# One wait for free rows per part of four units, in place of one per unit, ahead of the gathers of a graph network's second pass

## The chip, the cores and the metric

The kernel runs on one core of a Trainium2 chip. The metric is the device time of one execution in microseconds (us). The engines are called as in the profile: PE (matrix products), DVE (elementwise on vectors), ACT (ScalarE), POOL (GpSimd), SP (issues transfers). A "q" behind a name (SPq) marks the engine's instruction queue, for instance a transfer that it issues.

## What is computed

Two message passing layers on a graph of 12,500 nodes with 160 features each and 200,000 edges, sorted by target. The change lies in the second layer. Cut to what matters:

```
h = silu(edge_attr_16 @ Wfc1 / 4)
w = h @ Wfc2 / 8                       # 192 weights for each edge
f = x @ Wl1                            # a table with a row of 160 for each node
e0, e1 = f[src]                        # gathered for each edge
mid0 = w0 * e0 * sh0
mid1 = w3 * einsum('eum,em->eu', e1, sh1) / sqrt(3)
mid2 = w1[:, :, None] * e0[:, :, None] * sh1[:, None, :]
mid3 = w2[:, :, None] * e1 * sh0
sums = segment_sum(concat(mid0, mid1, mid2, mid3), dst)    # 384 for each node
...
x = layernorm(x + sc + alpha * conv)   # from the means over each node's edges
```

## The kernel before

The kernel is one program of stages: prepare tables (`prepare`), first layer over the edges (`edges`, `softmax`, `reduce_values`), per-node work (`middle`), second layer over the edges (`edges1`), per-node end (`final`). All of the change is in `edges1`, in the POOL engine's function `fetch`.

`edges1` walks a staircase. The 200,704 padded edges are 392 **units** of 512 edges (four tiles of 128). The nodes are 98 blocks of 128. A **step** handles one unit for one block of targets; a unit whose edges belong to several blocks has several steps, and there are 492 steps, walked from the last edge to the first. In each step:

- SP issues five transfers: three for the basis of the edge attributes (`load_basis`, line 249), one for the harmonics `y` (line 1983) and one for the targets `dst` (line 1985). They go into rings of 4 steps. SP issues those of a step when the step four before has been used: it waits for `hid`, for `weighted` and for `near`.
- PE makes the hidden layer three steps ahead and the radial weights two steps ahead (lines 2047 and 2060), then adds up the step's messages with a one-hot matrix (line 2071).
- ACT scales the weights by the harmonics (lines 2101 and 2104), two steps ahead, for which it waits for the `y` and `dst` of that step, and makes the one-hot matrix.
- DVE makes the messages (lines 2171 and 2172, eight instructions that each add one to the semaphore `product`) and adds PE's sums to the running ones (line 2213, once a step). Before it reads the gathered rows of a unit it waits for `landed` to reach the unit's number.

POOL gathers the rows of `f` for the edges: four gathers of 128 rows (line 2012) for a unit. The rows lie in a ring `rows_of_units` of 32 units. POOL works by **parts** of four units, `fetch(part, place, first)`; there are 98 parts. The first eight fill the ring and wait for nothing; then a loop of eleven rounds of eight parts, and two more parts. In these 90 parts POOL must not overwrite rows that DVE still reads: `until_back` holds for each unit the number of steps after which it is no longer needed, and POOL loads that number into a register and waits for `product` to reach it times 8. `tell` waits until a unit's gathers have landed and adds one to `landed`; the unit's number follows one unit later, and for the last unit of a part in the next part. `copy` (line 1998) copies the source numbers of the next part. `issued` is a semaphore that POOL increments after its waits.

Of the kernel before, what the change touches and what calls it, by code (L numbers as in the profile page):

```python
# [35 lines left out]
RING = 4  # L36
# [1830 lines left out]
def edges1(nc, idx_d, y_d, rbf_d, table, unit_row, slot_row, b128, keep, until_row, sources, sources_in, w1, iota, room, sums_d, issued):  # L1867


    steps = b128.shape[1]  # L1870
# [5 lines left out]
    UNITS = PARTS * RING  # L1876
    with ExitStack() as ctx:
        def sb(n, shape, dt=F32):
            return ctx.enter_context(nc.sbuf_tensor(f"f_{n}", shape, dt))

        def sem(n):
            return ctx.enter_context(nc.semaphore(f"f_{n}"))
# [7 lines left out]
        def of_room(at, *shape):  # L1890
# [8 lines left out]
        until_back = sb("until_back", list(until_row.shape), I32)  # L1899
# [25 lines left out]
        hid, silu, radial, weighted, product, hot, multiplied, added, copied, landed = (  # L1925
            sem(n) for n in ("hid", "silu", "radial", "weighted", "product", "hot", "multiplied", "added", "copied",
                             "landed"))
        near = sem("near")
        PRODUCT = 8
# [33 lines left out]
        @block.sync  # L1963
        def _(sp):
            sp.dma_start(w_1[:], w1["Wfc1"]).then_inc(weights, 16)
            for half in range(2):
                into = w_2[half * CS:(half + 1) * CS]
                for at, source, n in ((W0, 0, CS), (W2, 2 * CS, CV), (W1, CS, CS), (W3, 2 * CS + CV, CV)):
                    sp.dma_start(into[:, at:at + n], w1["Wfc2"][:, source:source + n]).then_inc(weights, 16)
            sp.wait_ge(parted, 5)  # L1970
            stack_weight(sp, parts_1, stack_1, stacked)

            sp.wait_ge(turned_round, 6)

            def units(s):
                return numbers(nc, ENGINE.SP, unit_back, s, groups - 1)

            def body(s, r, i, unit):
                at = sp.snap(unit * GROUP)
                wait(sp, hid, s - (RING - 1))  # L1980
                load_basis(sp, rbf[:, r, :], rbf_d, at, rbf_in[r])
                wait(sp, weighted, s - (RING - 1))
                sp.dma_start(y[:, r], y_d[unit]).then_inc(attrs_in[r], 16)
                wait(sp, near, (s - (RING - 1)) * 2)
                sp.dma_start(dst[:, r, :], idx_d[unit][:, T:2 * T]).then_inc(attrs_in[r], 16)

            numbered_rounds(sp, units, body)

        @block.gpsimd
        def _(pool):  # L1990
            pool.wait_ge(sources_in, 16)

            def tell(r, part):
                pool.wait_ge(gathered[r], (part + 1) * 16 * T)
                pool.sem_inc(landed, 1)

            def copy(u, place):
                nc.gpsimd.tensor_copy(src[:, place, :],
                                      sources[:, bass.ds((groups - RING - u) * T, RING * T)]).then_inc(copied, 1)

            def fetch(part, place, first, last=False):
                u = part * RING
                pool.wait_ge(copied, part + 1)
                pool.sem_inc(issued, 1)
                for r in range(RING):
                    if not first:
                        until = pool.value_load(until_back[0:1, bass.ds(u - UNITS + r, 1)], min_val=1, max_val=steps)
                        pool.wait_ge(product, until * PRODUCT)
                        pool.sem_inc(issued, 1)
                    for t in range(T):  # L2010
                        at = (RING - 1 - r) * T + t
                        pool.indirect_dma_start(  # L2012
                            out=rows_of_units[:, (place * RING + r) * T + t, :], out_offset=None, in_=table,
                            in_offset=bass.IndirectOffsetOnAxis(ap=src[:, place, at:at + 1], axis=0),
                        ).then_inc(gathered[r], 16)
                    if r >= 1:
                        tell(r - 1, part)
                    elif not first or place:
                        tell(RING - 1, part - 1)
                    if r == 1 and not last:  # L2020
                        copy(u + RING, (place + 1) % PARTS)

            parts = groups // RING
            turns = parts // PARTS
            copy(0, 0)
            for place in range(PARTS):
                fetch(place, place, True)
            pool.wait_ge(turned_round, 6)
            with pool.Fori(1, turns) as turn:
                for place in range(PARTS):  # L2030
                    fetch(turn * PARTS + place, place, False)
            for part in range(turns * PARTS, parts):
                fetch(part, part % PARTS, False, part == parts - 1)
            tell(RING - 1, parts - 1)
# [504 lines left out]
```

## Time and profile before

| | |
|---|---|
| three executions | 11390.80, 11401.02, 11430.68 us, median 11401.02 |
| profiled execution | 11390.8 us |
| its span, first to last instruction | 11389.0 us |
| granted PE clock, mean | 0.787 |
| busy share PE, DVE, ACT, POOL | 71%, 60%, 45%, 44% |
| gathers of line 2012 | 1568, first at 7937.8 us, last at 11092.5 us |
| additions of line 2213 | 491, first at 8096.1 us, last at 11229.8 us |

The span runs from the first to the last instruction. Times in the rows are counted from its start. In a row of a stretch's table the busy time of an engine comes first and, in brackets, how many of its instructions fell into the stretch, then the granted PE clock, the busy share of the DMA engines and their GB/s. In a timeline, square brackets hold how long the engine had been idle before the instruction and what ended that ("issue": nothing that the profile shows).

### The profile page before, as it was taken

The page shows a single profiled execution, that of the slowest core. Times are in us where ns is not written, and L with a number is a line of the kernel's source. Part 1 is how long each engine was busy: PE and PEld are TensorE (multiplying, and loading weights), DVE is VectorE, ACT ScalarE, POOL GpSimd, SP SyncE. Part 2 cuts the span into 40 slices and gives each one's busy share as a digit, 9 for nine tenths or more (in the row PEclk, how much of TensorE's full clock was granted, in tenths as well). Part 3 has the DMA queues.
Part 4 walks back from the last instruction along what each step waited for, and adds up shares of the span by engine and source line. Part 5 has one row for each costly group of instructions (what it writes and reads, how often), then busy time and mean ns, then how long its engine had stood idle before and what let it go on. Part 6 is the DMA issues. An engine that isn't in the chain of part 4 may idle for free. (4 is left out here: it accounts for less than half of the span.)

```text
span 11389.0 us, 195279 instructions
## 1 busy us (share of the span) xinstructions
PE 8056.4 (71%) x43972; PEld 6317.3 (55%) x43973; DVE 6806.3 (60%) x16742; ACT 5145.2 (45%) x16950; POOL 5011.5 (44%) x5222
## 2 busy tenths in 40 slices
PE   4667666676677677777776666996476767766668
PEld 3656655575666566676665555895233334333336
DVE  6555555555555555556555557786365556555557
ACT  5444444444444444444444444115355555555446
POOL 1444444444444444444444442871544444445440
PEclk7777777767777767767777777998788888888889
DMA  7322222222222222222222221766233333333335
GB/s 215 64 65 61 64 63 64 64 64 64 63 64 63 66 62 63 65 65 65 63 62 65 63 65 48 238 212 117 74 87 83 86 88 92 91 86 91 82 84 160
DMA packets 971867, 967.97 MB, mean 85 GB/s; under 512 B 452751, under 2 KB 788751, under 8 KB 971663
## 3 DMA queue, kind: packets, MB, share of 16 engines
q0 software_dynamic: 225792, 385.65, 14.0%
q1 hardware_dynamic: 512032, 346.40, 11.3%
q10 hardware_dynamic: 233936, 234.90, 6.1%
q14 instruction: 88, 0.71, 0.0%
q8 instruction: 19, 0.31, 0.0%
HBM read 677.57 MB, written 288.65 MB: 85 GB/s over the span
## 5 line engine op out<-in xcount | busy, mean ns | idle before, releaser
L742 POOL DMA_INDIRECT e_g_src<-table_src,e_idx x1568 | 1499.8, 956 | 3308.8 <-DVE e_msg L1002 2547.4
L781 PE MATMUL e_ps_t<-ident,e_m 128*128 128x128 f32 (+1 forms) x7840 | 1600.2, 355 | 1758.6 <-ACT e_m2t L874 971.7
L781 PEld LDWEIGHTS e_ps_t<-ident,e_m 128*128 128x128 f32 (+1 forms) x7840 | 1197.0, 180 | 1988.2 <-ACT e_m2t L874 1051.1
L2012 POOL DMA_INDIRECT f_e<-table,f_src x1568 | 1488.4, 949 | 1647.8 <-DVE sums L2171 960.7
L742 POOL DMA_INDIRECT e_g_dst<-table_dst,e_idx x1568 | 1489.3, 950 | 477.6 <-issue 477.0
L2071 PE MATMUL f_ps_a<-sums 128*128 128x384 f32 x3936 | 1609.5, 558 | 12.7 <-issue 11.1
L893 ACT ACTIVATE e_ps_v<-e_ps_v 128x128 f32<-128x128 f32 x392 | 102.7, 262 | 2436.4 <-remote 2088.2
L2060 PE MATMUL f_ps_w<-f_w,f_hidden 64*128 64x192 f32 x3936 | 533.6, 397 | 891.8 <-DVE sums L2171 774.5
L1001 DVE TENSOR_TENSOR e_mixed_v<-e_ps_v,e_y 128x384 f32<-128x384 f32 x392 | 218.4, 557 | 1582.0 <-ACT logits L895 1121.9
L2071 PEld LDWEIGHTS f_ps_a<-sums 128*128 128x128 f32 x3936 | 809.2, 217 | 632.0 <-issue 318.6
L874 ACT ACTIVATE e_m1t<-e_ps_t 128x512 f32<-128x512 f32 (+1 forms) x1176 | 690.9, 599 | 803.9 <-PE e_ps_t L781 461.8
L2171 DVE TENSOR_TENSOR f_ey<-f_e,f_ps_w 128x384 f32<-128x384 f32 x492 | 272.5, 554 | 1098.5 <-ACT f_ps_w L2104 771.7
L2060 PEld LDWEIGHTS f_ps_w<-f_w,f_hidden 64*128 64x128 f32 x3936 | 363.8, 215 | 1001.6 <-DVE sums L2171 861.0
L837 PEld LDWEIGHTS e_ps_h<-e_w_h,e_m2t 128*128 128x128 f32 x3136 | 627.9, 233 | 318.2 <-issue 224.4
L1001 DVE TENSOR_TENSOR e_vy<-e_msg,e_ps_w 128x384 f32<-128x384 f32 x392 | 216.9, 553 | 903.6 <-ACT e_ps_w L954 579.0
L838 PE MATMUL e_ps_h<-e_w_h,e_m2t 96*128 96x96 f32 x3136 | 752.5, 327 | 0.0
L807 PE MATMUL e_ps_v<-e_w_v,e_m1t 128*128 128x64 f32 x3136 | 743.7, 324 | 0.0
L808 PE MATMUL e_ps_v<-e_w_v,e_m1t 128*128 128x64 f32 x3136 | 698.5, 310 | 0.0
L797 PE MATMUL e_ps_t<-e_m1t,e_w_first 96*128 96x512 f32 x784 | 629.5, 899 | 79.4 <-issue 62.9
L806 PE MATMUL e_ps_v<-e_w_gate,e_m1t 96*128 96x36 f32 x3136 | 641.4, 292 | 20.5 <-ACT e_m1t L874 17.5
L874 ACT ACTIVATE e_m2t<-e_ps_t 128x512 f32<-128x512 f32 (+1 forms) x784 | 437.4, 595 | 454.2 <-remote 347.4
L837 PE MATMUL e_ps_h<-e_w_h,e_m2t 128*128 128x64 f32 x3136 | 639.2, 291 | 2.4 <-ACT e_partial L916 2.4
(268 smaller groups left out, 18325.6 us busy)
## 6 DMA issues: line engine op xcount, KB each, us to landing
edge_values<-e_h ACTq DMA_DIRECT2D x392, 330.0 KB
r_h<-edge_values SPq DMA_DIRECT2D x196, 660.0 KB, 4.0
sums<-sums ACTq DMA_DIRECT2D x492, 192.0 KB
e_g_src<-table_src,e_idx POOLq DMA_INDIRECT x1568
e_g_dst<-table_dst,e_idx POOLq DMA_INDIRECT x1568
f_e<-table,f_src POOLq DMA_INDIRECT x1568
f_rbf<-basis SPq DMA_DIRECT2D x492, 48.0 KB
basis<-t_part SPq DMA_DIRECT2D x42, 448.0 KB, 3.1
```

The lines of the kernel that those rows point to most:

```text
L742: pool.indirect_dma_start(out=into[:, r, t, :], out_offset=None, in_=table, in_offset=bass.IndirectOffsetOnAxis(ap=idx[:, r, c:c + 1], axi ...
L781: last = nc.tensor.transpose(ps_t[bank][0:channels, t * P:(t + 1) * P], rows(t), ident[:])
L797: nc.tensor.matmul(ps_t[1][:], w_first[:], m1t[0:MID, 0, :], start=True, stop=True).then_inc(turned, 1)
L806: nc.tensor.matmul(mix_v[:, t, 0:VS], m1t[0:MID, 0, tile], w_gate[:], start=True, stop=True)
L807: nc.tensor.matmul(mix_v[:, t, VS:VS + 2 * CV], m1t[:, 1, tile], w_v1[:], start=True, stop=True)
L808: last = nc.tensor.matmul(mix_v[:, t, VS + 2 * CV:VS + 4 * CV], m1t[:, 2, tile], w_v2[:], start=True, stop=True)
L837: nc.tensor.matmul(mix_h[:, t, 0:2 * CV], m2t[:, 0, tile], w_h1[:], start=True, stop=True)
L838: last = nc.tensor.matmul(mix_h[:, t, 2 * CV:HA], m2t[0:MID, 1, tile], w_h2[:], start=True, stop=True)
L874: nc.scalar.activation(into, ps_t[bank][0:rows, :], ACT.Copy).then_inc(taken, 1)
L2012: pool.indirect_dma_start(out=rows_of_units[:, (place * RING + r) * T + t, :], out_offset=None, in_=table, in_offset=bass.IndirectOffsetOn ...
L2060: last = nc.tensor.matmul(ps_w[r % 2][:, t * 256:t * 256 + WE], hidden[rows, r % 2, n * P:(n + 1) * P], w_2[rows, :], start=True, stop=True)
L2071: last = nc.tensor.matmul(ps_a[slot][:, 0:ACC1], onehot[:, r, t, :], q[:, r, t, :], start=t == 0, stop=t == T - 1)
```

## The change

The register load of `until` and the wait for `product` stood inside the loop over the four units of a part, once for each unit. They now stand ahead of the part, once, with the number of the part's last unit (`u - UNITS + RING - 1`). The numbers rise from unit to unit, so that the last one's covers the other three. The increment of `issued` moves with them. The first eight parts wait for nothing, as before.

```diff
             def fetch(part, place, first, last=False):
                 u = part * RING
+                if not first:
+                    until = pool.value_load(until_back[0:1, bass.ds(u - UNITS + RING - 1, 1)], min_val=1,
+                                            max_val=steps)
+                    pool.wait_ge(product, until * PRODUCT)
+                    pool.sem_inc(issued, 1)
                 pool.wait_ge(copied, part + 1)
                 pool.sem_inc(issued, 1)
                 for r in range(RING):
-                    if not first:
-                        until = pool.value_load(until_back[0:1, bass.ds(u - UNITS + r, 1)], min_val=1, max_val=steps)
-                        pool.wait_ge(product, until * PRODUCT)
-                        pool.sem_inc(issued, 1)
                     for t in range(T):
                         at = (RING - 1 - r) * T + t
                         pool.indirect_dma_start(
```

## Rows read from the trace of the kernel before

**Rows 1.** Page, costliest groups: xcount, busy us, mean ns, idle before.
```profile
L2012 POOL DMA_INDIRECT f_e<-table,f_src x1568 | 1488.4, 949 | 1647.8 <-DVE sums L2171 960.7
```
**Rows 2.** Three stretches of the stage: gathers on POOL (line 2012), busy (count).
```profile
7937.00:8104.00 167.00, 124.37 (x132) 0.55 0.30 70
8104.00:11094.00 2990.00, 1363.98 (x1437) 0.84 0.33 87
11112.00:11208.00 96.00, 0.00 (x0) 1.00 0.28 78
```
**Rows 3.** The same three stretches: additions on DVE (line 2213), busy (count).
```profile
7937.00:8104.00 167.00, 0.61 (x1) 0.55 0.30 70
8104.00:11094.00 2990.00, 276.94 (x456) 0.84 0.33 87
11112.00:11208.00 96.00, 14.45 (x24) 1.00 0.28 78
```
**Rows 4.** Waits of DVE and ACT, 8104 to 11094: us, times, longest.
```profile
DVE f_ey L2171 <- ACT f_ps_w L2104: 760.1, 133, 25.2
...
ACT f_ps_w L2101 <- remote: 653.9, 75, 17.9
```
**Rows 5.** Timeline of SP's transfer issues without gathers, 11120 to 11145.
```profile
11123.40 0.35 SPq L1985 DMA_DIRECT2D f_dst<-idx  x1
11123.94 1.31 SPq L249 DMA_DIRECT2D f_rbf<-basis  x3
...
11139.14 0.35 SPq L1985 DMA_DIRECT2D f_dst<-idx  x1
```
**Rows 6.** Timeline of SP's transfer issues in the unbroken run of gathers.
```profile
8008.53 0.70 SPq L1985 DMA_DIRECT2D f_dst<-idx  x1
8018.32 5.60 SPq L249 DMA_DIRECT2D f_rbf<-basis  x3
8028.84 0.69 SPq L1983 DMA_DIRECT2D f_y<-harmonics  x1
...
8093.93 0.70 SPq L1985 DMA_DIRECT2D f_dst<-idx  x1
```
**Rows 7.** Stretches from burst start to burst start: gathers on POOL, busy (count).
```profile
8187.30:8260.40 73.10, 30.39 (x32) 0.87 0.33 87
9580.60:9589.20 8.60, 3.86 (x4) 0.67 0.42 110
10523.40:10553.30 29.90, 15.23 (x16) 0.79 0.33 86
10851.40:10899.00 47.60, 22.76 (x24) 0.79 0.31 80
```
**Rows 8.** The same stretches: additions on DVE (line 2213), busy (count).
```profile
8187.30:8260.40 73.10, 7.27 (x12) 0.87 0.33 87
9580.60:9589.20 8.60, 1.20 (x2) 0.67 0.42 110
10523.40:10553.30 29.90, 2.44 (x4) 0.79 0.33 86
10851.40:10899.00 47.60, 3.65 (x6) 0.79 0.31 80
```
**Rows 9.** Timeline of POOL in the burst of 16.
```profile
10529.61 0.95 POOL L2012 DMA_INDIRECT f_e<-table,f_src  x1 [1.47 <-DVE f_dot L2172]
10530.86 0.94 POOL L2012 DMA_INDIRECT f_e<-table,f_src  x1 [0.30 <-issue]
...
10534.69 0.95 POOL L2012 DMA_INDIRECT f_e<-table,f_src  x1 [0.31 <-issue]
```
**Rows 10.** Waits of POOL, 8104 to 11094: us, times, longest.
```profile
POOL f_e L2012 <- DVE sums L2171: 960.7, 142, 13.6
...
POOL f_e L2012 <- DVE f_ey L2171: 233.3, 25, 21.6
...
POOL f_e L2012 <- DVE f_dot L2172: 3.1, 2, 1.7
```

## The prediction, on record before the changed kernel was seen

> **What bounds the kernel now.** Three things are read, one inside the other. First the page: the gathers of the last message pass (line 2012) show 1568 instructions of 949 ns on POOL and more idle time (1647.8 us) than busy time, ended by DVE. POOL is not the engine that sets the end; it runs ahead and waits for rows to come free [rows 1]. So the ordinary reading is that its waits are free of charge. The second step is to ask whether the gathers themselves are.
>
> The stage is cut in three by what POOL does, with the gathers counted in one table and the steps (one addition of line 2213 each) in the other [rows 2, 3]. In 11112 to 11208 us there is no gather at all and 24 steps take 96.0 us: 4.0 us a step. In 8104 to 11094 us there are 1437 gathers and 456 steps in 2990 us: 6.56 us a step. At 4.0 us those steps are 1824 us, so 1166 us of this stretch are **excess** that is there only while gathers are. In 7937 to 8104 us POOL issues its first 132 gathers without a break, and one step is added in 167 us.
>
> Who is late during gathers? DVE waits for ScalarE's scaled weights (760.1 us), and ScalarE at line 2101 waits 653.9 us for something no engine of the trace did: a transfer of SP [rows 4]. SP's own timeline shows why. Without gathers, its five transfers of a step (three of line 249, one of 1983, one of 1985) follow each other at some 0.45 us where nothing holds them, and line 1985 comes every 3.9 us (from 11123.40 to 11139.14 in four steps) [rows 5]. In the unbroken run of gathers the same line comes at 8008.53 and, four steps on, at 8093.93: 21.35 us a step, 4.3 us a transfer [rows 6]. So SP's transfers are held up while POOL issues gathers, whereas POOL's own pace (1.25 us from gather to gather) stays the same. SP has little lead (its waits let it load a step only when the step four before has been used), so the steps stop soon after a burst of gathers begins.
>
> **What a burst costs.** POOL's gathers come in bursts, since it waits once per unit of four gathers, and the length of a burst is what the change alters. Four stretches from the start of one burst to the start of a later one, with whole numbers of steps [rows 7, 8]; the excess is the time less 4.0 us a step:
> - one burst of 4: 8.6 us, 2 steps, excess 0.6 us;
> - four bursts of 8: 73.1 us, 12 steps, 25.1 us, so 6.3 us each;
> - two bursts of 12: 47.6 us, 6 steps, 23.6 us, so 11.8 us each;
> - one burst of 16: 29.9 us, 4 steps, 13.9 us; but in it POOL stood 1.47 us after the fourth gather [rows 9], so it is not one piece.
>
> From 4 to 8 the excess grows by 5.7 us and from 8 to 12 by 5.5 us. Four gathers take 4 x 1.25 = 5.0 us (0.95 us busy and 0.30 us idle for each) [rows 9]. So past the first four gathers, every gather costs the whole of its time: about one step is covered by what SP had already loaded, the rest is standstill, and resuming costs a little more. The cost of a stretch is about gathers x 1.25 us less some 4 us for every **break**. This can be tested on the whole stretch: POOL waited for DVE 142 + 25 + 2 = 169 times there [rows 10], and (1437 x 1.25 - 1166) / 169 = 3.7 us a break.
>
> **The change, part by part.**
> - Moved and merged waits. The first eight parts (128 gathers) are as before. For the other 90 parts there were up to four places to wait, and the trace has 169 waits, 1.9 a part. Afterwards there is one, before the first gather of the part, for the last of the four units. A burst of 16 gathers lasts 20 us in which little more than one step ends, and the next wait needs four more units, at least four steps. So each part waits, and there are 90 bursts of 16.
> - Cost of a burst of 16. From the 12-burst with four more gathers: 11.8 + 5.0 = 16.8 us. SP is not quite dead in that time (one transfer per 4.3 us, of the five that a step needs), which can save up to 0.2 x 4.0 = 0.8 us of the recovery. I take 16.4. By the break price it would be 20 - 3.7 = 16.3, which agrees. Lower bound: the one 16 in the trace, 13.9, pause included. Upper bound: 11.8 with a growth of 5.7 as from 4 to 8, so 17.5.
> - Sum: 90 x 16.4 = 1476 us against 1166 us: **+310 us**. With the bounds: 90 x 13.9 = 1251, +85; 90 x 17.5 = 1575, +409.
> - Register loads and waits removed: 270 loads of `until`, 270 waits, 270 increments of `issued`. The idle time between two gathers is 0.30 us inside a unit and 0.31 us where a unit ends in the midst of a burst [rows 9]; those instructions are under the same gap, so their removal gives nothing. If they did show, 270 x 0.01 us is 3 us, and that gain would also bring gathers closer together, the wrong way. Taken: 0.
> - What is queued behind the new wait: the sixteen gathers of the part, and the `tell` that reports the last unit of the part before. Before, that unit was reported after a wait for one unit's room, now for four. Its reader, DVE, is then 28 units back, and at 6.56 us a step or more that is over 180 us of cover, so nothing waits there. A later start of rows (up to 3 units, some 25 us) is covered by the same. If the cover were gone each part would pay its gather latency; with 28 units it can't be.
> - Copies of sources (line 1998), SP's transfers, PE, ACT and DVE instructions: the same in number and order. Stages before and after: untouched.
>
> The gathers' traffic does not explain the stop: the DMA engines are 0.30 busy in the unbroken run and 0.28 without any gather [rows 2]. A rule of the Trainium skill (DMA: Bandwidth & Descriptors, section on SWDGE vs HWDGE vs iDMA) says that inside each DMA engine the software and hardware queues are separate and taken in turn. If that were all there is between the two, bursts of any length would be alike and the sum would be 0. The rows of the unbroken run speak against it.
>
> **The sum** is made against the profiled execution, 11390.8 us (span 11389.0): 11390.8 + 310 = **11701 us**; I say 11700. That execution is the fastest of the three shown; the median lies 10 us above it, so 11710 would do as well.
>
> **Rivals.**
> - *No change (within 0.3%).* The excess goes with the number of gathers, 1166 / 1437 = 0.81 us each, however they are grouped: 1440 x 0.81 = 1166, 11391 us. For it: total POOL and DMA work is the same. Against it: 0.15 us per gather in the burst of 4, 0.79 in those of 8, 0.98 in those of 12. The same time comes out by the skill's rule above.
> - *Faster.* SP's queue gets one whole further step through inside a long burst. In the unbroken run it needs 21.35 us for the five transfers and a burst of 16 lasts 20, so it is near. Then a burst costs 16.4 - 4.0 = 12.4 us, 90 of them 1116 us, -50 us: 11341 us. It decides for faster below 1166 / 90 = 12.96 us a burst. Against it: 8 to 12 shows no bending (5.5 us for 5.0 us of gathers).
> - *Slower by less.* POOL's queue pauses inside the bursts as in the 16 of rows 9 and SP uses the pause: 13.9 us a burst, +85 us, 11476 us. Such pauses are rare in the trace where no room is waited for.
> - *Slower by more.* After 15 us of standstill PE comes back at the lower clock (0.79 granted over the 12-bursts against 0.87 over the 8s, rows 7) and the steps after a burst take longer than 4.0 us: one more us on each of four steps is 90 x 4 = 360 us more, 12060 us.
> - That the change does nothing can be excluded: 169 waits over 90 parts must become at most 90 or so.
>
> **Chances and range.** My forecast 0.72 (11600 to 11800); slower by less 0.10; no change 0.08; faster 0.07; slower by more 0.03. That is slower 0.85, same 0.08, faster 0.07, where "same" is within 0.3%, about what a measurement of this kernel can tell from nothing. The range 11470 to 11800 takes in the forecast and the weaker slow case and leaves out the rest.
>
> **What would show each step.** In the profile after: POOL waits for DVE at line 2012 about 90 times after the first gathers, each longer (9 us or more), in bursts of 16 with 0.30 us between; cycles of 28 to 44 us with 3 to 7 steps, 16 to 17 us over 4.0 us a step; line 1985 on SP at most twice within a burst; 4.0 us a step after the last gather, as before; ScalarE's wait at line 2101 longer in total by some 200 us or more. It is wrong if the excess of a burst of 16 is under 13 us, if line 2213 comes at another pace than 4.0 us away from gathers, or if DVE begins to wait for gathered rows.

## Result: slower by 3.2%, and the profile after

| | before | after |
|---|---|---|
| executions, us | 11390.80, 11401.02, 11430.68 | 11777.16, 11793.17, 11791.85 |
| median | 11401.02 | 11791.85 |
| ratio, 95% interval | | 1.0324 [1.0287, 1.0363] |
| span of the profiled execution | 11389.0 | 11833.4 |

The medians differ by 391 us where 310 us were forecast (11701 us); the median lies inside the stated range, 8 us under its upper bound of 11800 us. The two profiled executions differ by more, 444 us: the one before is the fastest of its three, the one after is some 40 us slower than the median of the others and lies outside the range. So their stretches overstate the difference by some 50 us.

The page after has the gathers under line 2013. Busy time is the same as in [rows 1], the idle time ahead of them is 2079.7 us instead of 1647.8 us, 432 us more:

```profile
L2013 POOL DMA_INDIRECT f_e<-table,f_src x1568 | 1488.9, 950 | 2079.7 <-DVE sums L2172 1091.5
```

The stretches that answer to [rows 2, 3], gathers of line 2013 and then additions of line 2214: the first 128 gathers, the 90 parts, and the end without gathers.

```profile
7953.00:8120.00 167.00, 121.53 (x128) 0.53 0.31 69
8120.00:11542.00 3422.00, 1367.35 (x1440) 0.79 0.30 76
11560.00:11656.00 96.00, 0.00 (x0) 1.00 0.27 75
```

```profile
7953.00:8120.00 167.00, 0.61 (x1) 0.53 0.31 69
8120.00:11542.00 3422.00, 278.62 (x458) 0.79 0.30 76
11560.00:11656.00 96.00, 14.42 (x24) 1.00 0.27 75
```

Away from gathers a step still takes 96.0 / 24 = 4.0 us. In the stretch of the 90 parts 458 steps would take 1832 us, so 1590 us are excess, against 1166 us before: +424 us. The stages around it did not change: the first gather comes 16 us later than before, and from the last addition to the end of the span it is 162 us instead of 159 us. So the loss is all in the excess.

POOL's waits in the stretch of the 90 parts, which answer to [rows 10] (us, times, longest):

```profile
POOL f_e L2013 <- DVE sums L2172: 1091.5, 58, 37.0
POOL f_e L2013 <- DVE f_ey L2172: 539.5, 32, 22.8
POOL f_e L2013 <- issue: 401.2, 1323, 2.1
```

POOL has 58 + 32 = 90 waits for DVE where there were 169: one a part, as forecast. 1590 / 90 = **17.7 us a burst of 16**, where 16.4 was taken. Three stretches from burst start to burst start, which answer to [rows 7, 8], gathers first and additions second:

```profile
8322.60:8407.80 85.20, 30.39 (x32) 0.78 0.29 74
11347.60:11449.70 102.10, 45.62 (x48) 0.77 0.29 75
9788.60:9830.70 42.10, 15.20 (x16) 0.80 0.29 75
```

```profile
8322.60:8407.80 85.20, 7.29 (x12) 0.78 0.29 74
11347.60:11449.70 102.10, 7.32 (x12) 0.77 0.29 75
9788.60:9830.70 42.10, 3.65 (x6) 0.80 0.29 75
```

Less 4.0 us a step they give 18.6, 18.0 and 18.1 us a burst.

ACT's waits that the profile puts down to "remote" (a semaphore was raised and no instruction of an engine had just ended) grew at both of its lines: at line 2102 by 100 us, from the 653.9 us of [rows 4], where 200 us or more were forecast, and at line 2094 by 285 us. First the row before the change, of the same instruction at line 2093, then the two after:

```profile
ACT f_hidden L2093 <- remote: 326.4, 63, 7.7
```

```profile
ACT f_ps_w L2102 <- remote: 753.7, 80, 17.3
ACT f_hidden L2094 <- remote: 611.4, 66, 25.3
```

And this is one such burst in the timeline of all engines; its gathers run from 11347.65 to 11367.5:

```profile
11347.65 0.95 POOL L2013 DMA_INDIRECT f_e<-table,f_src  x1 [14.24 <-DVE sums L2172]
...
11353.00 2.85 PE L2072 MATMUL f_ps_a<-sums 128*128 128x384 f32 x8
...
11357.91 0.61 DVE L2214 SCALAR_TENSOR_TENSOR sums<-sums,f_ps_a 128x384 f32<-128x384 f32 x1 [3.53 <-issue]
...
11361.11 0.38 ACT L2094 ACTIVATE f_hidden<-f_ps_h 128x256 f32<-128x256 f32 x1 [8.49 <-remote]
...
11363.20 4.94 PE L2072 MATMUL f_ps_a<-sums 128*128 128x384 f32 x8
...
11371.78 0.56 DVE L2172 TENSOR_TENSOR f_ey<-f_e,f_ps_w 128x384 f32<-128x384 f32 x1 [13.06 <-ACT f_ps_w L2105]
```

One step runs at full pace, then DVE starts its next addition 2 us after PE's sums were done, with nothing shown that it waits for. ACT's hidden layer at 11361.11 and PE's products that need it still follow inside the burst, and DVE's next message begins 4 us behind it. The clock has a part in it: the same eight products take 2.85 us at the start of the burst and 4.94 us in it (the mean granted clock after is 0.79 in the stretch, where it was 0.84). That is some 2 us of the 17.7 us.

### The profile page after: what moved, and what is told of

Same layout as the page of the kernel before. It is cut to its first block and busy times, and to the rows that moved or that the text cites. A ratio compares the mean times of both kernels' runs of the same rounds, so it can differ in the third digit from the quotient of the medians.

```text
span 11833.4 us, 193665 instructions
## 1 busy us (share of the span) xinstructions
PE 8101.8 (68%) x43972; PEld 6326.4 (53%) x43973; DVE 6807.6 (58%) x16742; ACT 5158.6 (44%) x16950; POOL 5019.3 (42%) x5222
## 3 DMA queue, kind: packets, MB, share of 16 engines
q0 software_dynamic: 225792, 385.65, 13.8%
## 5 line engine op out<-in xcount | busy, mean ns | idle before, releaser
L2013 POOL DMA_INDIRECT f_e<-table,f_src x1568 | 1488.9, 950 | 2079.7 <-DVE sums L2172 1091.5
L2072 PE MATMUL f_ps_a<-sums 128*128 128x384 f32 x3936 | 1648.0, 567 | 23.1 <-issue 21.3
L2061 PE MATMUL f_ps_w<-f_w,f_hidden 64*128 64x192 f32 x3936 | 557.6, 411 | 1162.4 <-DVE sums L2172 645.1
L2117 ACT ACTIVATE sums<-iota,f_rel 128x128 f32<-128x128 f32 x1968 | 628.6, 390 | 16.0
```

The lines of the kernel that those rows point to most:

```text
L2013: pool.indirect_dma_start(out=rows_of_units[:, (place * RING + r) * T + t, :], out_offset=None, in_=table, in_offset=bass.IndirectOffsetOn ...
L2061: last = nc.tensor.matmul(ps_w[r % 2][:, t * 256:t * 256 + WE], hidden[rows, r % 2, n * P:(n + 1) * P], w_2[rows, :], start=True, stop=True)
L2072: last = nc.tensor.matmul(ps_a[slot][:, 0:ACC1], onehot[:, r, t, :], q[:, r, t, :], start=t == 0, stop=t == T - 1)
```

## Experiments

The runs below were made in three groups, each on a chip of its own, on which the kernel before has medians of 11488, 11514 and 11494 us; each ratio is to runs of it on the same chip. Kernels without a ratio were run once, on the chip with 11488 us (no gathers, short rows) or that with 11494 us (memsets, plain transfers), and their results leave out or replace the later rows.

### Are the gathers the cause, and what about them?

**No gathers in the 90 parts** (after; waits, copies and reports stay).

```diff
-                    for t in range(T):
+                    for t in range(T if first else 0):
...
```

> The changed kernel without the gathers of the 90 later parts: POOL still waits, copies and tells in the same places, but issues only the first 128 gathers; DVE works on the rows of those, so the result leaves out the later rows. If the gathers are what the steps wait for, all 457 steps after the first burst take 4.0 us and the 1590 us over 4.0 us a step in the changed kernel go: 11792 - 1590 = about 10200 us. If the steps were slow for another reason (the granted PE clock over the whole stage, the harmonics' and basis transfers by themselves), most of the 1590 us would stay and the time be over 11000 us.

Measured: 10316 us. The stretch behind the first gathers has 487 additions in 1968 us, 4.04 us a step. The whole excess goes with the gathers.

```profile
8184.00:10152.00 1968.00, 292.88 (x487) 1.00 0.28 77
```

**Rows of a tenth of the length** (after).

```diff
+                    width = D if first else 16
...
-                            out=rows_of_units[:, (place * RING + r) * T + t, :], out_offset=None, in_=table,
+                            out=rows_of_units[:, (place * RING + r) * T + t, 0:width], out_offset=None,
+                            in_=table if first else table.rearrange("n (a b) -> (n a) b", b=16),
```

> The changed kernel with the same number of gathers on POOL in the same places, but in the 90 later parts each row is 16 numbers (64 bytes) long instead of 160 (640 bytes), so a tenth of the bytes; the rest of the rows keeps old values, which the result then shows. If the steps are stopped by POOL's issuing of gathers, nothing changes: 11792 us, within 60 us. If they are stopped by the gathers' bytes in the DMA engines, nine tenths of the 1590 us go: about 10360 us.

Measured: 11830.68 us. 459 additions in 3400 us, an excess of 1564 us against 1590 us, though the DMA engines' busy share fell from 0.30 to 0.19:

```profile
8139.00:11539.00 3400.00, 278.99 (x459) 0.79 0.19 45
```

Bytes are not what stops the steps. The Trainium skill (DMA: Bandwidth & Descriptors, section on SWDGE vs HWDGE vs iDMA) says that each DMA engine takes the software's and the hardware's queues in turn. This run does not speak against that: with a tenth of the bytes the excess stayed, so the steps do not lose their time to what the gathers move.

**POOL as busy, but with memsets** (after without gathers; a memset of 1300 numbers for each).

```diff
+                        if not first:
+                            pool.wait_ge(rested, (part - PARTS) * (RING * T) + r * T + t + 1)
+                            pool.sem_inc(issued, 1)
+                            nc.gpsimd.memset(idle[:, 0:1300], 0.0).then_inc(rested, 1)
+                            continue
...
```

> The changed kernel with each gather of the 90 later parts replaced by a memset of 1300 numbers (1.2 us) on a scratch area, so that POOL is as busy as before in the same bursts of 16 but issues no transfer; the later rows are left out of the result. If a busy POOL stops the steps, the time stays near 11,850 us. If it is the gathers, it is near that of the kernel without gathers, 10,320 us, plus up to 200 us where 16 memsets with their waits (1.4 us each) take longer than four or five steps of 4.0 us.

**Plain transfers from POOL's queue** (after; 128 neighbouring rows instead of indexed ones).

```diff
+                        if not first:
+                            pool.dma_start(rows_of_units[:, (place * RING + r) * T + t, :],
+                                           table[at * P:(at + 1) * P, :]).then_inc(gathered[r], 16)
+                            continue
```

> The changed kernel with each gather of the 90 later parts replaced by a plain transfer of 128 neighbouring rows of the same size, issued by POOL in the same place, so without a list of indices; the result has other rows. If any transfer that POOL issues stops the steps, the time stays near the changed kernel, 11,850 us, in proportion to how long POOL takes for one. If the reading of indices is what does it, the time is near 10,320 us.

Measured: 10350.58 us with memsets and 10316.31 us with plain transfers, both as without gathers. In the second, 1440 transfers of the same 80 KB went out and the DMA engines were busier than ever (0.48), yet a step took 1980 / 487 = 4.07 us. With memsets it took 2026 / 488 = 4.15 us. First POOL's row of the memsets in the list of groups (busy, mean) and the additions in their stretch, then both for the plain transfers:

```profile
L2018 POOL MEMSET sums<- 128x1300 f32 x1440 | 1702.5, 1182 | 315.5 <-POOL sums L2018 203.0 <-DVE sums L2182 98.4 <-DVE f_dot L2183 5.0
```

```profile
8157.00:10183.00 2026.00, 294.76 (x488) 0.99 0.26 75
```

```profile
L2014 POOL DMA_DIRECT2D f_e<-table x1440 | 764.5, 538 | 1066.8 <-DVE sums L2176 979.7 <-issue 55.2 <-DMA f_e<-table 29.8
```

```profile
8170.00:10150.00 1980.00, 294.69 (x487) 0.99 0.48 136
```

So neither a busy POOL, nor transfers issued by it, nor their bytes stop the others. The number of packets is not it either: the pages count 225792 packets of POOL's queue with gathers and with plain transfers alike. It is something in the indexed gather itself; what in it (the reading of its indices, for instance) was not tried. In proportion to POOL's time (538 ns against 950) the plain transfers should have cost hundreds of us if their kind did not matter; they cost none that can be seen.

### Who stands still?

**Three transfers of SP a step instead of five** (after). The basis is stored with its 96 rows in the first stage, and the last pass loads a step's rows in one transfer.

```diff
-                load_basis(sp, rbf[:, r, :], rbf_d, at, rbf_in[r])
+                sp.dma_start(rbf[:, r, :], rbf_d[:, bass.ds(at, GROUP)]).then_inc(rbf_in[r], 16)
```

> The changed kernel (bursts of 16), with three transfers of SP a step instead of five: the basis is stored with its 96 rows in the first stage (three more stores of 128 x 1792 there for each piece, 0 to 90 us), and the last pass loads a step's 96 rows in one transfer instead of three; the bytes loaded are the same. Theory that SP's transfer issues are held up by POOL's gathers (4.3 us each): 13 us a step in a burst instead of 21 us, a step more per burst gets through, 90 x 3 to 4 us = 270 to 360 us less: about 350 us under the changed kernel, so near the kernel before. Theory that something else of POOL's gathers stops the steps: no gain, 390 to 480 us over the kernel before.

Measured: ratio 1.0332 [1.0294, 1.0369], the same as the change alone (1.0324). In the unbroken first run of gathers SP's cycle did fall, from 21.35 us a step [rows 6] to about 15 us (13 were expected):

```profile
8120.48 0.70 SPq L1981 DMA_DIRECT2D f_rbf<-basis  x1
...
8135.19 0.70 SPq L1981 DMA_DIRECT2D f_rbf<-basis  x1
...
8150.59 0.71 SPq L1981 DMA_DIRECT2D f_rbf<-basis  x1
```

But a burst of 16 still cost (3394 - 458 x 4.0) / 90 = 17.4 us:

```profile
8212.00:11606.00 3394.00, 279.12 (x458) 0.79 0.27 76
```

The timeline of one burst says why; its gathers run from 10667.56 to 10687.35:

```profile
10676.52 0.30 PE L2048 MATMUL f_ps_h<-f_rbf,f_stack 96*64 96x256 bf16 x2
...
10680.41 0.73 SPq L1981 DMA_DIRECT2D f_rbf<-basis  x1
10687.86 0.62 DVE L2214 SCALAR_TENSOR_TENSOR sums<-sums,f_ps_a 128x384 f32<-128x384 f32 x1 [12.41 <-issue]
...
10690.42 0.38 ACT L2094 ACTIVATE f_hidden<-f_ps_h 128x256 f32<-128x256 f32 x1 [16.41 <-remote]
```

SP had issued by 10681 what it could; its next transfer waits for ACT. Three queues can be told apart here:

- ACT began line 2094 at 10690.42. In the kernel that line waits for two semaphores, `hid` and `radial`; both are raised by PE, neither by a transfer. PE's product for the hidden layer is recorded as ended at 10676.82. The kept trace has updates of `hid` at 10690.39 and 10690.62 and none in the burst before, where at 10665.27 one came 0.02 us behind the product. So ACT lacks a semaphore's value, which comes over 13 us behind the recorded end of PE's work. The trace misses some updates, and the ends of products are modelled, so it stays open whether PE finished late or only its report did.
- DVE stood 12.4 us before its addition and began 0.5 us behind the last gather. Its line 2214 waits for PE's sums, for its own last addition and for ACT's store of the sums four steps back, issued at 10674.72. The profile names none of the three, and the trace lacks the updates that would decide.
- SP's queue is slow by itself: its register instructions that wait for nothing take 0.70 us (median of 259, from 5 us into a burst on) and 0.03 us away from gathers. With memsets or plain transfers on POOL they take 0.03 us all along.

So SP's transfers are not what the steps wait for: while the gathers run, SP's instructions are slow, ACT gets late what PE reports, and all goes on when the gathers end. It is hardly the fetching of instructions: the page after counts 56 packets for instructions in the whole execution, fewer than the 90 bursts. What it is in the chip that the indexed gathers hold up, these runs don't tell.

**The same single transfer in both passes** (before).

> The kernel before with the same stored basis, loaded in one transfer in both passes over the edges. Theory of SP's issues: faster than before by 200 to 500 us, most of it in the last pass; rival: same or slower by the longer first stage.

Measured: ratio 1.0018 [0.9996, 1.0039]. No gain: the number of SP's transfers is of little account at the shorter bursts either. In this run and in the one before the first stage is some 30 us longer (the first gather of the first layer starts at 243.1 and 242.8 us, and between 211.6 and 213.9 us in the others), so a gain of that size could hide in it, but not the 200 to 500 us that were expected.

### Is it the length of the bursts?

**One wait per two units** and **one per eight units** (after).

```diff
-                if not first:
-                    until = pool.value_load(until_back[0:1, bass.ds(u - UNITS + RING - 1, 1)], min_val=1,
...
                 for r in range(RING):
+                    if not first and r % 2 == 0:
+                        until = pool.value_load(until_back[0:1, bass.ds(u - UNITS + r + 1, 1)], min_val=1,
...
```

```diff
-                if not first:
-                    until = pool.value_load(until_back[0:1, bass.ds(u - UNITS + RING - 1, 1)], min_val=1,
+                if not first and place % 2 == 0:
+                    until = pool.value_load(until_back[0:1, bass.ds(u - UNITS + 2 * RING - 1, 1)], min_val=1,
...
```

> One wait per two units (8 gathers) instead of per four. Theory of bursts: 180 bursts of 8 at 6.3 us each are 1134 us, some of them merge into 16 because two steps can end in the 10 us of a burst, so 11360 to 11550 us, near the kernel before. Theory that the shorter lead of the gathered rows costs the time (31 units before, 28 after, here 30): a third of the loss, 11530 us. Theory that the number of waits and register loads matters and fewer are better: faster than before.

> One wait per eight units: 45 bursts of 32 gathers instead of 90 of 16. Theory of bursts: the second half of a burst costs its 20 us less one step that SP still gets through in 21 us (4.0 us), so 17.7 + 16 to 20 = 33.7 to 37.7 us a burst, 1517 to 1697 us against 1590: 11720 to 11900 us, about the same as the changed kernel. Theory of the lead (24 units instead of 28): another 130 us for each unit of lead, 12310 us. A price per break that stays the same at every length (2.3 us from the changed kernel: (1800 - 1590) / 90) gives 45 x 2.3 = 104 us more, 11896 us.

Measured: per two units 1.0100 [1.0063, 1.0137], per eight 1.0439 [1.0405, 1.0473]. On the first chip's scale these are 11515 and 11902 us: 0, +114, +391 and +501 us for waits per one, two, four and eight units. The additions in the 90 parts of each:

```profile
8156.00:11312.00 3156.00, 279.22 (x459) 0.82 0.32 82
```

```profile
8165.00:11694.00 3529.00, 277.67 (x459) 0.77 0.28 74
```

The excess is 3156 - 1836 = 1320 us and 3529 - 1836 = 1693 us. With 112 + 18 = 130 waits of POOL in the first (bursts of 8 that often run together into 16) and 45 bursts of 32 in the second, a burst of 32 costs 37.6 us. The lead theory (a price for each unit that the rows come closer) wanted 12310 us for the eight; it falls. So does the idea that SP gets a further step through in a long burst: 37.6 lies at the top of the 33.7 to 37.7 us forecast. The costs of a burst by length are now 0.6 (4), 6.3 (8), 11.8 (12), 17.7 (16) and 37.6 us (32), that is 1.25 us a gather less 4.4, 3.7, 3.2, 2.3 and 2.4 us. The first three are from single stretches of the kernel before, the last two are means over 90 and 45 bursts.

### Breaking the bursts

**POOL waits for each unit's own landing** (before).

```diff
-                    if r >= 1:
-                        tell(r - 1, part)
-                    elif not first or place:
-                        tell(RING - 1, part - 1)
+                    tell(r, part)
...
```

> The kernel before (one wait per unit) in which POOL waits after each unit's four gathers until they have landed, instead of one unit later. So every burst is 4 gathers with a pause behind it. Theory of bursts: a burst of 4 costs 0.6 to 0.9 us instead of the 6 to 12 us of the longer ones, 360 x 0.9 = 324 us against 1166 us; POOL's own cycle of 5 us and a landing (some 1.8 us) becomes the bound, 360 x 6.8 = 2450 us for the stretch of 2990 us: about 540 us faster than before, and 250 us at least. Theory that a pause on POOL is only lost time, since the steps are slowed by the number of gathers: same or slower than before.

Measured: 0.9855 [0.9825, 0.9886], 165 us faster: right in direction, a third of the size. The pause behind the four gathers is 3.4 us, not 1.8 us, and it is there in the first 32 units too. POOL's cycle of 8.1 us a unit became the bound; DVE now waits for POOL's report of the rows (line 1995), 1176.9 us in all. POOL's timeline, and then DVE's waits (us, times, longest):

```profile
9507.26 0.94 POOL L2012 DMA_INDIRECT f_e<-table,f_src  x1 [0.30 <-issue]
9511.56 0.95 POOL L2012 DMA_INDIRECT f_e<-table,f_src  x1 [3.36 <-DVE f_dot L2168]
```

```profile
DVE f_ey L2167 <- POOLq L1995: 1176.9, 285, 8.0
```

**That and the single basis transfer** (before).

> The kernel before with the one transfer of the basis in both passes, and with POOL waiting for each unit's landing behind its four gathers in the last pass. If both act on the same cost, the gains don't add up: the last pass is bound by POOL's 6.8 us a unit or by the 4.0 us a step, so some 600 us faster than before at most; if they act on different costs they add up to 750 us or more.

Measured: 0.9883 [0.985, 0.9915], no better than the landing alone. That the gains don't add up was forecast, the size was not.

**A pause of 1.8 us behind each unit** (before, and after with the same lines).

```diff
...
                         ).then_inc(gathered[r], 16)
+                    wait(pool, rested, part * RING + r)
+                    pool.sem_inc(issued, 1)
+                    nc.gpsimd.memset(idle[:, 0:2000], 0.0).then_inc(rested, 1)
                     if r >= 1:
```

> The kernel before (one wait per unit) with a pause of POOL of about 2 us behind each unit's four gathers: a memset of 2000 numbers on a scratch area. Theory of bursts: a burst of 4 costs 0.9 us, and POOL's cycle of 5.0 + 2.1 = 7.1 us a unit is the bound: 360 x 7.1 = 2556 us for the stretch of 2990 us, less 65 us for the pauses in the first 32 units: about 370 us faster than before, 150 us at least. Rival: the other engines' queues need a quiet time longer than 2 us before they go on, so that pause and gathers act as one long burst: slower than before, up to 300 us.

> The changed kernel (one wait per four units) with the same pause of about 2 us behind each unit's four gathers. If the length of an unbroken burst is all that the change acts through, the time is that of the kernel before with the same pauses, within 60 us. If the merged waits cost something of their own (a shorter lead, rows reported later), the difference of 390 us between the two kernels stays.

Measured: 0.9423 [0.9397, 0.945] on the kernel before and 0.939 [0.9361, 0.9418] on the changed one, medians 10823.9 and 10780.13 us where the kernel before took 11493.54 us. POOL issues its gathers in fours, 6.7 us from unit to unit, and the clock's mean in the stretch is 0.93 instead of 0.84 and 0.79. The timeline of the kernel before with pauses, then its additions in the 90 parts, then those of the changed kernel with pauses:

```profile
9504.69 0.94 POOL L2014 DMA_INDIRECT f_e<-table,f_src  x1 [0.30 <-issue]
9505.63 1.78 POOL L2020 MEMSET sums<- 128x2000 f32 x1
9507.58 0.95 POOL L2014 DMA_INDIRECT f_e<-table,f_src  x1 [0.17 <-POOL sums L2020]
```

```profile
8238.00:10658.00 2420.00, 273.96 (x451) 0.93 0.40 107
```

```profile
8185.00:10604.00 2419.00, 273.26 (x450) 0.93 0.40 107
```

451 steps in 2420 us are 5.37 us a step against 6.56 before, an excess of 616 us. How much of the gain is the higher clock was not separated. Part of the excess is POOL's own bound, 360 units of 6.72 us: POOL no longer waits for room. The gain forecast was 370 us and it is 670 us. POOL's cycle is 6.72 us where 7.1 us was taken (360 x 0.38 = 137 us), and with POOL as the bound no rows are left over at the end: the last addition comes 13 us after the last gather instead of 137 us (124 us). And the two kernels, 391 us apart without pauses, take the same time with them (the changed one is 44 us ahead, the intervals just overlap). So the merged waits cost nothing by themselves that can be seen; they act through the length of the bursts.

## Why the prediction was right, and where it was not

- *The waits become 90, in bursts of 16.* Right: 90 waits, and idle times of 0.30 us between gathers.
- *Away from gathers a step takes 4.0 us; the excess is there only with gathers.* Right, and shown by leaving them out (4.04 us a step over the whole pass).
- *The number of gathers does not set the price, their grouping does.* Right: the same 1440 gathers cost an excess of 1166, 1320, 1590 and 1693 us with four groupings of the waits. The rival of no change falls with it, also in the form in which only the taking in turn of the queues stood between the two.
- *A burst of 16 costs 16.4 us.* This is the term that was mis-sized: 17.7 us on average in the profiled execution, 0.2 us over the upper bound. 90 x 1.3 = 117 us, which is all that the profiled stretch (+424 us) has over the forecast of +310 us. By the medians, with 1166 us for the excess before, it is (1166 + 391) / 90 = 17.3 us, just under the bound; that the time fell inside the range, by 8 us, is partly luck. I had taken off up to 0.8 us because SP still issues a transfer every 4.3 us in a burst, and had the break worth 3.7 us at any length. It is worth less behind a long burst, 2.3 us after 16. The steps come back later and on a lower clock; how much of the 1.3 us is the clock was not separated.
- *The late one is SP, whose transfers are held up.* This step of the mechanism failed. SP's queue is slowed, but with three transfers instead of five SP was quicker and the time stayed. The reading of [rows 4] was wrong already: "remote" was taken for a transfer of SP. Line 2101 of ACT waits for SP's transfers and for PE's `radial`, and in the kept trace of the kernel before all 75 of these waits (653.9 us) were ended by an update of `radial`, in the median 6.6 us behind the last recorded end of PE's products. The sign that went with it missed too: that wait grew by 100 us, not 200, and the one at line 2094, for PE alone, by 285 us. The forecast survived it because its price per burst came from rows and not from SP's cycle.
- *Register loads and waits removed are worth nothing.* Nothing contradicts it; it was not tried by itself.
- *The shorter lead is covered.* Right: no growth beyond the burst price at 24 units of lead, and the changed kernel with pauses is not behind.
- *Faster, since SP gets a further step through a long burst.* Refuted at 16 and again at 32 gathers.
- *Slower by more, through the clock.* The clock does drop (4.94 us for eight products that take 2.85 us), but all that a burst costs over the forecast is 1.3 us, where this rival wanted 4 us.

## What to carry to other kernels

An engine that waits "for free" still sets the pattern in which its work falls on the others: before merging waits or unrolling a batch of indexed gathers, compare how fast the other engines go during the batch and away from it. Here the four gathers between two waits were almost free and every further one in a row cost about its full 1.25 us, so the cure was the opposite of the change: shorter batches with a quiet time of 2 us, worth 6%. And name the engine that is late only after a run in which it was relieved; where the profile says "remote", look in the kernel for every semaphore that the line waits for, and who raises it, before a transfer is blamed.

## What was not expected of the hardware

- While POOL issues indexed gathers back to back (0.95 us each, 0.30 us between), the steps nearly stop. SP's register instructions that wait for nothing take 0.70 us instead of 0.03 us, and in one burst ACT got a semaphore of PE over 13 us behind the recorded end of PE's work. In that burst DVE stood 12.4 us ahead of an addition and began it 0.5 us behind the last gather; in both bursts shown the next message began 4 to 5 us behind it.
- The same number of memsets (1182 ns each) or of plain transfers (538 ns each, 80 KB) on POOL does not do it: 4.15 and 4.07 us a step where the gathers make 7.5.
- A pause of 1.8 us behind every four gathers is enough to bring the steps of that pass from 6.56 us to 5.37 us. Whether a shorter one would do was not tried.
